# Experts' second product of tiles 8 to 38 from one fp32 product to three bf16 products

### Which function is being tuned?

```python
def _L0_ffn_ref(x, W1, W2, Wr):
    E, DFF, TOPK = (8, 512, 2)
    logits = jnp.einsum('btd,ed->bte', x, Wr)
    probs = jax.nn.softmax(logits, axis=-1)
    topk_vals, topk_idx = jax.lax.top_k(probs, TOPK)
    ...
    h = jax.nn.silu(jnp.einsum('btd,efd->btef', x, W1))
    y = jnp.einsum('btef,edf->bted', h, W2)
    return jnp.einsum('bte,bted->btd', gate, y)
```

### What does the change do?

For tiles 8 to 38 the second product is `high(HF) x high(W2) + high(HF) x low(W2) + low(HF) x high(W2)`, twelve bf16 matmuls instead of four fp32 ones; tiles 0 to 7 stay as they were. The high half of a number is the upper 16 bits of its fp32 form, read in place as bf16 with a step of two elements; `HF` is the stationary operand, `W2` the moving one. The low halves of `W2` (`W2L`) are made once by POOL, eight subtractions of 128 x 512 during the first attention, into room that `HL` and `SELB` have left by then. The low half of each hidden tile (`HFL`) is made by VectorE, one subtraction of 128 x 512 a tile, and TensorE waits for it ahead of its last four matmuls. VectorE's loop in the experts goes tile by tile instead of by groups of four.

```diff
+SPLIT_FROM = 8
...
+        W2H = WB[:].rearrange("p e k d -> p (e k d)").bitcast(BF16) \
+            .rearrange("p (e k d h) -> p e k d h", e=NE, k=KF, h=2)[:, :, :, :, 1]
+        W2L = HLS[:, 0:NE * DFF].rearrange("p (e k d) -> p e k d", e=NE, k=KF)
+        HFH = [x.rearrange("p k s -> p (k s)").bitcast(BF16).rearrange("p (k s h) -> p k s h", k=KF, h=2)[:, :, :, 1]
+               for x in HF]
...
+            def second_weights_lo(e):
+
+                nc.gpsimd.tensor_tensor(W2L[:, e], WB[:, e], W2H[:, e], ALU.subtract).then_inc(s["w2_lo"], 1)
+
             def beside(c, t):
 
+                if c == 1 and t == 1:
+                    pool.wait_ge(s["ld_w2"], 16)
+                    pool.wait_ge(s["a_sel_ps"], 10)
+                if c == B - 1 and t == 1:
+                    pool.wait_ge(s["a_sent"], 16 * 2 * PIECES * (B - 1))
+                if c in (1, B - 1) and 1 <= t <= NE // 2:
+                    second_weights_lo(NE // 2 * (c > 1) + t - 1)
...
                     o = PS[:, 4 + m % 2, i * D:i * D + D]
+                    if t < SPLIT_FROM:
+                        for k in range(KF):
+                            last = mm(o, HF[n % 3][:, k, :], WB[:, e, k, :].rearrange("p o c -> p (o c)"), start=k == 0,
+                                      stop=k == KF - 1)
+                        last.then_inc(s["f_y"], 1)
+                        return
+                    if f == 0 and t == SPLIT_FROM:
+                        pe.wait_ge(s["w2_lo"], NE)
                     for k in range(KF):
-                        last = mm(o, HF[n % 3][:, k, :], WB[:, e, k, :].rearrange("p o c -> p (o c)"), start=k == 0,
+                        for w in (W2H, W2L):
+                            mm(o, HFH[n % 3][:, k, :], w[:, e, k, :].rearrange("p o c -> p (o c)"),
+                               start=k == 0 and w is W2H, stop=False)
+                    pe.wait_ge(s["f_hl"], hl_made(f, t))
+                    for k in range(KF):
+                        last = mm(o, HFL[n % 3][:, k, :], W2H[:, e, k, :].rearrange("p o c -> p (o c)"), start=False,
                                   stop=k == KF - 1)
                     last.then_inc(s["f_y"], 1)
...
+                def hidden_lo(t):
+
+                    n = f * NTILE + t
+                    dve.wait_ge(s["f_hf"], n + 1)
+                    dve.wait_ge(s["f_y"], n - 2)
+                    v.tensor_tensor(HFL[n % 3], HF[n % 3], HFH[n % 3], ALU.subtract).then_inc(s["f_hl"], 1)
...
-                for g in range(3, NGRP):
-                    turned(g)
-                    identities(g)
+                for t in range(SPLIT_FROM, NTILE):
+                    g = t // 4 + 1
+                    late = 4 * g in [t0 for _, t0, _ in PHASES]
+                    turns = t % 4 == 2 + late and g < NGRP
+                    if turns:
+                        turned(g)
+                    hidden_lo(t)
+                    if turns:
+                        identities(g)
```

More of the change, by code:

```diff
@@ L222, in program @@
         QF = sb("QF", [P, 2, SP_])
-        HL = sb("HL", [P, 2, 2, SP_], BF16)
-        SELB = sb("SELB", [P, 2, 2, NG, P], BF16)
+        HLS = sb("HLS", [P, NE * DFF // 2 + 2 * 2 * SP_], BF16)
+        SELB = HLS[:, 0:NE * DFF // 2].rearrange("p (m i g r) -> p m i g r", m=2, i=2, g=NG)
+        HL = HLS[:, NE * DFF // 2:].rearrange("p (m i s) -> p m i s", m=2, i=2)
         QK = sb("QK", [P, 2, 2, NG, SPAN], BF16)
@@ L278, in program @@
         YS = [w2r[:, 1536 + 512 * i:1536 + 512 * i + 512].rearrange("p (t d) -> p t d", d=D) for i in range(NY)]
+        W2H = WB[:].rearrange("p e k d -> p (e k d)").bitcast(BF16) \
[3 more added lines that the diff above has]
+               for x in HF]
+        hfl = XT[:].rearrange("p i s -> p (i s)")[:, 0:3 * DFF // 2].bitcast(BF16)
+        HFL = [hfl[:, DFF * i:DFF * i + DFF].rearrange("p (k s) -> p k s", k=KF) for i in range(3)]
         XR = [XZ[:]] * B, [x[:, 0:2].rearrange("p j k d -> p (j k) d") for x in YL]
@@ L292, in program @@
             "bias_all_ps", "bias_all", "a_xn", "a_biased",
-            "wt_hi", "wt_lo",
+            "wt_hi", "wt_lo", "w2_lo", "f_hl",
             "a_steps", "h_var", "h_rstd", "a_xz", "a_xt_ps", "a_xt", "a_qk_ps", "a_qf", "a_hl",
@@ L317, in wait_sent, with hl_made @@
                 eng.wait_ge(s[f"f_sent{i}"], 16 * TOP_K * TB * n * (f + 1))
+        def hl_made(f, t):
+            return f * (NTILE - SPLIT_FROM) + t - SPLIT_FROM + 1
         def x_got(f, g):
@@ L440, in _ @@
             nc.gpsimd.memset(ONES[:], 1.0).then_inc(s["ones_ready"], 1)
-            nc.gpsimd.memset(SELB[:], 0.0).then_inc(s["sel_zero"], 1)
+            nc.gpsimd.memset(SELB, 0.0).then_inc(s["sel_zero"], 1)
             def rstd(k, name, n, c=TB, o=0):
```

### What did one profiled run look like?

How to read it: one execution, slowest core, us unless ns; L and a number is a source line. 1 busy time by engine, 2 the same in 40 slices (tenths; PEclk the granted TensorE clock), 3 DMA queues, 4 the chain that set the end, 5 groups by cost and what they waited for, 6 DMA issues and landing times.

```text
span 474.9 us, 14893 instructions
## 1 busy us (share of the span) xinstructions
PE 383.2 (81%) x5434; PEld 334.4 (70%) x5434; DVE 238.7 (50%) x914; ACT 233.2 (49%) x538; POOL 183.5 (39%) x195
## 2 busy tenths in 40 slices
PE   0799779999999897796999991489985699699950
PEld 0478759698789767486899991167775689599940
DVE  5468737669848843746411200746776643121105
ACT  8669645856656562243344450276741234154420
POOL 5400300020042462044776464101077527745560
PEclk9979989999999879699799997589995599799995
DMA  8757796687656012001333012300011312332118
GB/s 280 315 170 233 246 308 201 205 254 242 196 187 228 25 48 48 0 25 53 91 104 102 26 40 84 109 1 1 1 48 46 80 48 69 97 81 67 31 30 265
DMA packets 51638, 55.62 MB, mean 117 GB/s; under 512 B 6347, under 2 KB 40275, under 8 KB 51314
## 3 DMA queue, kind: packets, MB, share of 16 engines
q1 hardware_dynamic: 47026, 46.18, 31.8%
q0 software_dynamic: 4544, 8.50, 5.5%
HBM read 23.29 MB, written 31.10 MB: 115 GB/s over the span
## 4 chain that ended last, share of the span: by engine, by line
PE 57%; DVE 14%; issue 7%; DMA 7%; POOL 6%; ACT 5%; SPq 3%; POOLq 0%; DVEq 0%
PE PS L831 13%; PE PS L665 4%; PE PS L718 4%; POOL XS L514 3%; PE PS L814 3%; PE PS L816 3%; PE PS L815 3%; PE PS L617 3%; PE PS L565 3%; PE PS L725 2%; PE PS L644 2%; PE PS L650 2%; PE PS L581 2%; PE PS L788 2%; PE PS L679 1%
## 5 line engine op out<-in xcount | busy, mean ns | idle before, releaser
L526 POOL DMA_INDIRECT YY<-HYS,ID x78 | 76.5, 981 | 51.6 <-ACT HYS L1219 32.4
L831 PE MATMUL PS<-WB,HYS 128*128 x624 | 89.6, 289 | 0.0
L446 POOL TENSOR_TENSOR SM<-VE,NHALF 128x4 f32<-128x4 f32 x24 | 25.2, 1049 | 163.4 <-DVE VE L1331 152.3
L1202 ACT ACTIVATE HYS<-PS 128x512 f32<-128x512 f32 x78 | 46.8, 600 | 70.5 <-PE PS L816 70.2
L514 POOL DMA_INDIRECT XS<-W1R,SLOT x64 | 62.9, 982 | 43.3 <-DVE SLOT L1501 26.0
L831 PEld LDWEIGHTS PS<-WB,HYS 128*128 128x128 f32 x624 | 78.2, 197 | 1.1
L814 PE MATMUL PS<-QKM,WA 128*128 128x128 bf16 x312 | 61.0, 226 | 3.1 <-DVE QKM L1643 2.6
L816 PE MATMUL PS<-QKM,WA 128*128 128x128 bf16 x312 | 61.4, 227 | 0.0
L815 PE MATMUL PS<-QKM,WA 128*128 128x128 bf16 x312 | 60.8, 225 | 0.0
L1643 DVE COPY QKM<-PS 128x1024 bf16<-128x1024 bf16 (+1 forms) x20 | 13.5, 676 | 92.2 <-PE PS L788 92.2
L1384 DVE TENSOR_REDUCE NM<-PS 128x8 bf16<-128x512 f32 x64 | 41.0, 682 | 32.1 <-PE PS L617 32.0
(11 more groups left out here) (193 smaller groups left out, 721.8 us busy)
## 6 DMA issues: line engine op xcount, KB each, us to landing
XS<-SPARE SPq DMA_DIRECT2D x32, 524.0 KB, 5.8
QKM<-XS SPq DMA_DIRECT2D x78, 65.5 KB
QKM<-YY SPq DMA_DIRECT2D x16, 256.0 KB, 4.4
QK<-HLD SPq DMA_DIRECT2D x12, 288.0 KB, 3.8
QKM<-HLD SPq DMA_DIRECT2D x48, 72.0 KB, 3.0
HLD<-HL SPq DMA_DIRECT2D x24, 136.0 KB, 2.8
W1R<-in_W1t SPq DMA_DIRECT2D x1, 2048.0 KB, 14.1
WB<-in_W2t SPq DMA_DIRECT2D x1, 2048.0 KB, 16.1
```

The costliest lines, as they stand in the source:

```text
L446: nc.gpsimd.tensor_tensor(SM[:, k, o:o + c], VE[:, o:o + c], NHALF[:, o:o + c], ALU.pow) \
L526: pool.indirect_dma_start(out=YY[f], out_offset=to, in_=YS[n % NY][:, i, :], in_offset=None, bounds_check=NPAIRS - 1, oob_is_err=False) \
L831: last = mm(o, HF[n % 3][:, k, :], WB[:, e, k, :].rearrange("p o c -> p (o c)"), start=k == 0, stop=k == KF - 1)
L1202: fn(HF[n % 3], PS[:, n % 3, :].rearrange("p (k s) -> p k s", k=KF), ACT.Silu).then_inc(s["f_hf"], 1)
```

### How fast was the old version?

| what | value |
| --- | --- |
| median of three runs | 474.28 us |
| the profiled execution: its time, its span | 476.73 us, 474.9 us |
| busy, PE / VectorE / ScalarE / POOL | 81% / 50% / 49% / 39% |
| share of the chain that ended last: PE / VectorE / POOL | 57% / 14% / 6% |
| of it the second product (L831) | 13.0% |
| second product, L831: matmul passes in the trace | 624, 8 a tile, 78 tiles |
| first product, L814 to L816: matmuls in the trace | 936, 12 a tile |
| POOL: 78 sends back (L526), mean of one | 981 ns |
| POOL: fp32 sum of 128 x 512 (L475), mean of one | 1267 and 1366 ns |
| ScalarE: silu of one tile (L1202), mean | 600 ns |

### What happened to the run time?

The edit cost 5.5% of the run time.

The changed kernel takes 500.96 us (median of four runs, 499.19 to 502.46) against 473.99 us before: a ratio of 1.0554, 95% interval 1.0493 to 1.0615. It is slower by 27 us, where some 13 us less were forecast.

What follows compares the result with a forecast made beforehand. TensorE was taken to bound both expert stages once their rows are there. Savings of 6.8 to 8.7 us and 5.5 to 7 us, summed as 12 to 15 us, less about 1 us, gave 461.5 us, between 456 and 470 us.

Steps and rivals of the forecast that it cites:

- the price of the second product's twelve bf16 matmuls: Second product, tiles 8 to 38: twelve bf16 matmuls at the first product's pace cost about 0.67 us instead of 0.89 us.
- the forecast saving: TensorE, each changed tile: cheaper second product and no switch from fp32 save 0.22 to 0.28 us of 1.62 us.
- The other outcome that it named: Second product: step of two halves the pace, 1.3 us instead of 0.89 us, some 498 us; chance of slower 0.15.
- Where it acts: All 31 changed tiles count in the first experts (6.8 to 8.7 us), some 25 in the second (5.5 to 7 us).
- VectorE's subtraction: Low half in both expert stages: 0.69 us a tile, hidden except perhaps at the last tile, some 0.5 us a stage.
- POOL's sends: First experts: sends every 1.28 us, with some 8 us of idle time that caps what TensorE can give.
- POOL's eight subtractions: Low halves of the second weights, made during the first attention: they fall into POOL's idle time.

### Why was the prediction wrong?

**What decided.** The change made TensorE bound by its own instruction stream. A tile's expert is known only at run time, so TensorE's sequencer computes an address for each new slice of the weights. Each cost about 0.11 us, the new second product (hidden tile times second weights) needs eight of them a tile instead of four, and it no longer has the long fp32 matmuls under which they were computed. With the addresses of the new product fixed to one expert, and all else of the change in place, the kernel took 470.6 us instead of 501.0; with half of them it took 487.2 us; with all addresses, but contiguous operands in place of those with a step of two, 499.2 us. Four tiles took 9.31 us with sixteen addresses a tile, eight of them the first product's (the hidden layer), 7.53 us with twelve and 5.86 us with eight; the kernel before, with twelve, took 7.34 us.

**The step that failed** was the price of the second product's twelve bf16 matmuls: about 0.67 us, taken over from the pace of the twelve of the first product in the trace of before. It measured 1.21 us. The pace of 0.06 us a matmul is right for the engine, but it was read where it was borrowed. Before, eight fp32 passes of 0.11 us kept TensorE busy for 0.89 us with four addresses to compute; in that time the sequencer ran ahead (0.5 us in the tile at 238.9 us), and four of the first product's eight addresses were already computed when its turn came. After the change it is 0.10 us ahead, at every tile from 240 to 280 us. So the first product itself fell back, from 0.73 to 1.05 us, a term that the prediction did not have, and a tile took 2.26 us instead of 1.34 to 1.40, which is what the forecast saving leaves of 1.62. The address operations stood in the trace of before (four a tile for the second product, eight for the first, starting 0.12 us apart in the median), and the prediction did not price them: at that distance sixteen a tile come to some 1.9 us, an estimate that is already above the old tile.

**The other outcome that it named**, a slower kernel of 498 us, had nearly the right time by luck: its reason, a step of two in the operands that halves the pace of reads, was wrong. With contiguous operands the time stayed at 499.2 us, and with fixed addresses the strided matmuls ran at 0.056 us each. The Trainium skill, page "Advanced Engine Details and Errata", section "SBUF Cachelines", puts the penalty on accesses that each meet a new line of 16 bytes; a bf16 read with a step of two meets four elements in a line, and by that rule costs nothing. The trace agrees: 0.056 us a matmul with the step. "TensorE: Matmul & The Clock Gate" of the Trainium skill, section "Back-to-back issue gap", gives 134 cycles at 2.4 GHz, 56 ns, as the isolated gap of a matmul of 128 columns, and about 81 ns a matmul for a stream of weight loads and matmuls. With fixed addresses a stream of them ran at 56 ns each, at the full clock (1.00 from 241 to 271 us): the first figure is met, the second is not, and the measurement decides.

**Where it acts** was right in proportion, not in count. The prediction let all 31 changed tiles count in the first experts, and some 25 behind the last dispatch in the second (0.81); the stages grew by 12.7 and 10.4 us, a ratio of 0.82. But four tiles grew from 7.34 to 9.31 us, 0.49 us a tile, so by estimate only some 26 and 21 tiles showed in full. Before, POOL's first 16 sends of the first experts followed each other without a pause, so TensorE did not bound the stage from its start. The attention between the experts did not move (99.3 and 99.1 us).

**VectorE's subtraction** was forecast at 0.69 us a tile, hidden. It took 0.691 us, and TensorE's waits in the first experts do not name it; but it stretched POOL's sends, which the prediction had not counted. **POOL's eight subtractions** took 1.04 us each in the first attention; the first send of the first experts came 1.2 us later than before, and with fixed addresses and the same subtractions 0.4 us earlier, so little, if anything, can be laid to them.

**POOL's sends**, which the prediction took as the cap on the gain, were the right next limit, but not at 1.28 us a send: once TensorE was freed by fixed addresses, the 39 sends of the first experts took 1.08 us on average instead of 0.98, together 3.6 us more, and the stage gained 4.6 us where the cap had been put at 8. So even without the addresses the forecast 461.5 us was too low: that run took 470.6 us.

### What carries over to other kernels?

Before many short matmuls take the place of few long ones, count what the sequencer must do for each: an operand whose place is known only at run time costs an address for every new slice, here about 0.11 us, twice the 0.056 us of the matmul. A pace that is read next to slow instructions is borrowed from them; look for it where the fast ones stand alone, or fix the addresses in one run to see what the engine could do. If a short run of such matmuls is fast behind other work and then slows, as here (four at 0.06 us, then two every 0.24 us), look at the instruction stream before the operands.

### What did the runs show of the hardware that was not expected?

- An operation that computes an address shows 32 or 46 ns on TensorE's sequencer, but the pace falls by about 0.11 us for each, and from 240 to 280 us none starts less than 0.11 us after the one before it, in any of the five kernels. What the rest of it is (filling the new address into the weight load and the matmul, or a wait for the operation's result) no run here tells apart.
- bf16 matmuls of 128 x 128 with a step of two in the stationary operand, in the moving one or in both ran at 0.056 us each, 24 in 1.35 us with the contiguous ones of the first product.
- POOL's sends of 0.98 us took up to 1.48 us where they began during VectorE's subtraction of two SBUF tiles, as the one at 252.27 us did, 0.07 us into the subtraction. In the four kernels with the subtraction all 76 sends that took over 1.00 us had begun 0.07 to 0.54 us into one, and each ended some 0.85 us after the subtraction did. The Trainium skill, page "SBUF — State Buffer", section "Terms", says that VectorE and GpSimd take turns on one pair of ports, and that the loser waits in full; the stretched sends agree with it, but no run here took the subtraction alone away, so the ports as the cause are argued and not shown.
